# Query and key parts of a self attention stored by head feature, so that each stack row is one 16 KB piece

### Which function is being tuned?

```python
def heads(w, b):
    return (x @ w + b).reshape(bs, seq, H, HS).transpose(0, 2, 1, 3)
q = heads(Wq, bq)
k = heads(Wk, bk)
scores = jnp.einsum('bhqd,bhkd->bhqk', q, k) / SCALE
scores = jnp.where(causal_mask, jnp.float32(-1000000000000.0), scores)
probs = jax.nn.softmax(scores, axis=-1)
attn = jnp.einsum('bhqk,bhkd->bhqd', probs, v)
x = x + attn.transpose(0, 2, 1, 3).reshape(bs, seq, H * HS) @ Wm + bm
```

### Which lines change?

The columns of `Wq` and `Wk` are reordered in SBUF by four VectorE copies in the set-up, from (head, feature) to (feature, head) within each half of the heads. A partition of a computed part then holds one feature of one head, and its two halves are two neighbouring heads. `parts` gets the shape (2, 3, 128, 2, 512). A store writes one run of 2 KB from each partition; a stack row (one feature of all heads) reads one run of 16 KB, where it was 16 pieces of 1 KB. Each of the biases `bq` and `bk` is loaded by 16 small transfers in place of one. TensorE waits for the reordered weights before its first section. Beside that, `x_sums` is placed 0.001 behind its old place in the order of steps, which lets an `s_max` or `s_scores` of the same place go ahead of it, and TensorE's loop goes over all steps in place of those in which it takes part.

```diff
         if u >= 0:
-            put(u, "x_sums", u)
+            put(u + 0.001, "x_sums", u)
...
-            "parts": dram("parts", (2, 3, D, S), BF16),
+            "parts": dram("parts", (2, 3, P, C, S), BF16),
...
+        by_head = {n: pr_flat[:, i * C * D:(i + 1) * C * D].rearrange("p (k n) -> p k n", k=C)
+                   for i, n in enumerate(("Wq", "Wk"))}
...
         for n in ("Wq", "Wk", "Wv", "Wm"):
-            LOADS.append((w_self[n][:], a["L0_attn_" + n].rearrange("(c p) n -> p c n", p=P)))
+            dst = by_head[n] if n in by_head else w_self[n][:]
+            LOADS.append((dst, a["L0_attn_" + n].rearrange("(c p) n -> p c n", p=P)))
         for n in ("bq", "bk"):
-            LOADS.append((b_self[n][:], a["L0_attn_" + n].rearrange("(c p) -> p c", p=P)))
+            v = a["L0_attn_" + n].rearrange("(h c d) -> d h c", c=C, d=HS)
+            for d in range(HS):
+                LOADS.append((b_self[n][d * (H // C):(d + 1) * (H // C), :], v[d]))
...
-                                sp.dma_start(scratch["parts"][qk_, j, :, :].rearrange("(c p) s -> p c s", p=P),
-                                             part[qk_][:, j, :, :]).then_inc(stored.sem, 16)
+                                sp.dma_start(scratch["parts"][qk_, j, :, :, :], part[qk_][:, j, :, :]
+                                             ).then_inc(stored.sem, 16)
...
                                 sp.dma_start(stack[qk_][j * HS:(j + 1) * HS, :, :],
-                                             scratch["parts"][qk_, p, :, :].rearrange("(h d) s -> d h s", d=HS)
+                                             scratch["parts"][qk_, p, :, :, :]
+                                             .rearrange("(d h) c s -> d (h c) s", d=HS)
                                              ).then_inc(stacked.sem, 16)
...
+            pe.wait_ge(sems["weights_ordered"], 2 * C)
             pe.wait_ge(sems["weights_loaded"], 16 * len(LOADS))
...
-                todo = [step for step in sec.steps if step[0] not in OFF_PE]
...
-                for n, (name, i) in enumerate(todo):
+                for n, (name, i) in enumerate(sec.steps):
...
             dve.wait_ge(sems["weights_loaded"], 16 * len(LOADS))
+            for n, src in by_head.items():
+                for ch in range(C):
+                    V.tensor_copy(w_self[n][:, ch, :].rearrange("p (c d h) -> p c d h", c=C, d=HS),
+                                  src[:, ch, :].rearrange("p (h c d) -> p c d h", c=C, d=HS)
+                                  ).then_inc(sems["weights_ordered"], 1)
```

More of the change, by code:

```diff
@@ L115 @@
 COL_TILES, ROW_TILES = 2, 2
-OFF_PE = ("load", "x_base", "s_stats", "s_norm", "s_rest", "s_parts", "sc_stats", "sc_norm",
-          "l_stats", "l_norm", "l_sq", "l_qss", "l_qn", "r_stats", "r_norm", "r_best")
 PRODUCT_SIGNALS = {**PRODUCTS, "s_sums": HEADS_UP}
@@ L305, in attention_and_routing @@
             "weights_loaded", "raw_loaded", "constants_made", "weight_turned", "weight_copied", "setup_step",
-            "slots_cleared", "tables_made", "halves_made", "pads_made")}
+            "slots_cleared", "tables_made", "weights_ordered", "halves_made", "pads_made")}
         g_ready, g_taken = Tally(sem("product_ready"), n_product_signals), Tally(sem("product_taken"), n_products)
@@ L674, in cross_allowed @@
                 def cross_allowed(n):
-                    name, i = todo[n]
+                    name, i = sec.steps[n]
                     if name == "x_scores":
@@ L680, in cross_allowed @@
                             whole("l_qT", 0)
-                        if todo[n + 1][0] == "x_sums":
-                            cross_sums_allowed(todo[n + 1][1])
+                        if sec.steps[n + 1][0] == "x_sums":
+                            cross_sums_allowed(sec.steps[n + 1][1])
                         pe.wait_ge(s_done.sem, s_done.at(sec, max(SCORED[sec.kind][name, i] - NS, 0)))
@@ L694, in cross_sums_allowed @@
                     pe.wait_ge(s_done.sem, s_done.at(sec, SCORED[sec.kind]["x_scores", i]))
-                todo = [step for step in sec.steps if step[0] not in OFF_PE]
                 def cross_next(n):
-                    return n + 1 < len(todo) and todo[n + 1][0] in ("x_scores", "x_sums")
+                    return n + 1 < len(sec.steps) and sec.steps[n + 1][0] in ("x_scores", "x_sums")
                 def seen(dst, h, q, before_cross=None):
@@ L825, in _ @@
                         hp, j = divmod(i, KT)
-                        if todo[n - 1][0] not in ("s_max", "s_scores"):
+                        if sec.steps[n - 1][0] not in ("s_max", "s_scores"):
                             cross_allowed(n)
@@ L839, in _ @@
                         hp, j = divmod(i, KT)
-                        if todo[n - 1][0] not in ("s_max", "s_scores", "x_scores"):
+                        if sec.steps[n - 1][0] not in ("s_max", "s_scores", "x_scores"):
                             assert sec.kind == LAST
```

### Where does the old version spend its time?

One profiled execution on the slowest core, in us unless ns is written; L12 is line 12 of the kernel. 1 busy time (PEld: TensorE's weight loads), 2 busy tenths in 40 slices (PEclk: granted clock), 3 DMA queues, 4 the chain that ended last, 5 costly groups with the idle time before them and its releaser, 6 DMA issues. The chain is left out here.

```text
span 2304.5 us, 34733 instructions
## 1 busy us (share of the span) xinstructions
PE 1926.5 (84%) x12351; PEld 1125.7 (49%) x12351; DVE 1139.1 (49%) x2360; ACT 778.6 (34%) x1210; POOL 383.7 (17%) x387
## 2 busy tenths in 40 slices
PE   3679898999889998889898999889899399999910
PEld 2246335634553564356335634553563367767710
DVE  6614854585467448645854684467436201001012
ACT  0033452345244424533452345245337031131100
POOL 1004002400230042014002300330140100000056
PEclk9589999999999999999999999899999589999955
DMA  7405201600160025005201600160000033213045
GB/s 229 45 2 94 21 2 54 88 1 11 55 78 2 10 82 51 2 29 93 21 2 59 83 2 10 49 74 2 14 4 1 23 116 113 98 49 135 14 126 161
DMA packets 112404, 121.08 MB, mean 53 GB/s; under 512 B 9584, under 2 KB 106577, under 8 KB 112248
## 3 DMA queue, kind: packets, MB, share of 16 engines
q1 hardware_dynamic: 87232, 86.87, 18.8%
q10 hardware_dynamic: 18880, 17.48, 2.3%
q0 software_dynamic: 6144, 14.67, 2.0%
HBM read 79.04 MB, written 42.07 MB: 53 GB/s over the span
## 5 line engine op out<-in xcount | busy, mean ns | idle before, releaser
L592 ACT ACTIVATE pr_x<-psum,key_bias,k_inv 128x512 f32<-128x512 f32 x416 | 300.3, 774 | 343.5 <-PE psum L835 332.1
L1100 DVE TENSOR_TENSOR xn_x<-xn_x,pr_x 128x1024 f32<-128x1024 f32 x240 | 292.6, 1219 | 60.3 <-ACT pr_x L592 58.8
L835 PE MATMUL psum<-qT,xk 64*64 64x512 f32 x2176 | 300.7, 623 | 3.5 <-DVE sumT_x L1105 1.6
L847 PE MATMUL psum<-pr_x,xv 64*64 64x512 f32 x2176 | 285.8, 595 | 0.0
L982 DVE TENSOR_REDUCE nmax<-psum 128x1 f32<-128x512 f32 (+3 forms) x512 | 220.4, 484 | 64.2 <-PE psum L708 58.8
L576 ACT ACTIVATE pr_s<-psum 128x512 f32<-128x512 f32 x320 | 170.7, 608 | 182.7 <-PE psum L717 181.0
L1347 DVE TENSOR_TENSOR oe<-psum,b 128x512 f32<-128x512 f32 x24 | 16.6, 692 | 314.3 <-PE psum L1322 314.3
L705 PE MATMUL psum<-k_stack,q_stack 96*128 96x512 bf16 (+3 forms) x512 | 135.9, 326 | 38.2 <-DVE nmax L982 21.9
L1310 PE MATMUL psum<-xeT,w 128*128 128x384 f32 x512 | 167.3, 489 | 0.0
L1322 PE MATMUL psum<-w,hT 128*128 128x256 f32 x768 | 166.4, 379 | 0.0
L469 POOL TENSOR_TENSOR inv_r<-var_r,minus_half 128x4 f32<-128x4 f32 x8 | 8.1, 1007 | 895.1 <-DVE var_r L958 895.1
(11 more groups left out here) (213 smaller groups left out, 2707.7 us busy)
## 6 DMA issues: line engine op xcount, KB each, us to landing
w<-in_L_ffn_w SPq DMA_DIRECT2D x16, 1024.0 KB, 6.8
parts<-pr_s SPq DMA_DIRECT2D x48, 256.0 KB, 2.1
q_stack<-parts SPq DMA_DIRECT2D x48, 256.0 KB, 9.2
k_stack<-parts SPq DMA_DIRECT2D x48, 256.0 KB, 19.8
cb<-in_ctx SPq DMA_DIRECT2D x8, 1152.0 KB
expert_in<-xn_x ACTq DMA_DIRECT2D x12, 512.0 KB, 10.0
xe<-expert_in SPq DMA_DIRECT2D x8, 768.0 KB, 6.4
expert_out<-oe ACTq DMA_DIRECT2D x8, 768.0 KB, 3.7
```

Source lines behind the costliest of these rows:

```text
L592: nc.scalar.activation(pr_x[:, (2 * i + hh) % NPX, :], SX(k - 2 + hh), ACT.Exp, bias=bias, scale=k_inv[:, j * XH + h:j * XH + h + 1]).then ...
L835: mm(dst[to:to + XD, :], xk[lo:lo + XD, hp, j * P + to:j * P + to + XD], qT[lo:lo + XD, hp, :], start=True, stop=True, tile_position=(lo, to),
L847: mm(SUMS[rt][to:to + XD, :], xv[lo:lo + XD, j, 2 * hp + hh, :], pr_x[lo:lo + XD, (2 * i + hh) % NPX, :], start=j == 0, stop=j == KT - 1, ...
L1100: V.tensor_tensor(added, both_heads(i - 1) if j == 1 else added, both_heads(i), ALU.add).then_inc(tiles_added.sem, 1)
```

### How fast was the old version?

| what | value |
|---|---|
| time, median of three runs | 2306.31 us (2305.83 to 2308.47) |
| the profiled execution: its time, its span | 2306.29 us, 2304.5 us |
| TensorE matmul busy | 1926.5 us (84%) |
| VectorE busy | 1139.1 us (49%) |
| ScalarE busy | 778.6 us (34%) |
| stores of parts (`parts<-pr_s`) | 48 of 256 KB, 2.1 us from issue to landing |
| stack loads (`q_stack<-parts`, `k_stack<-parts`) | 48 of 256 KB each, 9.2 and 19.8 us |
| queue q1 | 87232 packets, 86.87 MB, 18.8% of 16 engines' span |

### Did it help?

Run time went up by 0.93%.

The changed kernel takes 2330.90 us (median of seven runs, 2327.17 to 2335.16) against 2306.31 us for the kernel before (seven runs on the same chip, 2303.16 to 2319.49): the ratio is 1.0093, with a 95% interval of 1.0068 to 1.0118. It is slower by about 0.9%, where a small gain was forecast. The ratio is estimated from all the runs and is not the quotient of the two medians, which lie 24.6 us (1.07%) apart. The profiled execution has a span of 2333.4 us, 28.9 us over the one before.

What follows compares the result with a forecast made beforehand. It took the stack loads to hold up work only at one first-section wait, and exponentials to end the joint loop. 10.4 us less 5 and some us of late loads: about 4 us gained, 2302.5 us, range 2296 to 2312.

Steps and rivals of the forecast that it cites:

- The swap changes no term of the joint sections' loop; 2 us either way: Joint sections: swapping x_sums and s_scores leaves the loop ended by the exponentials of the cross scores; allowed 2 us either way.
- With pieces of 16 KB the stack loads move twice as much a second: First section: rate about twice 99 to 116 GB/s, twelve loads land before about 71 us, TensorE's 10.4 us wait goes.
- The set-up pays 4 to 5 us for 30 small loads: Set-up: 15 more small transfers per queue, likely 7 us to issue; x and first statistics late, everything after 4 to 5 us later.
- Faster stack loads give nothing in the joint sections: Seven joint sections: the stack loads land while the cross attention runs, so faster ones gain nothing there.
- The rival: Stack loads: the 16 partitions each load writes set the rate; wait stays, set-up adds 5 us, 2311 us; slower's chance 0.24.

### Why was the prediction wrong?

The main cause of the measured outcome is the small part of the change that moves `x_sums` 0.001 later in the order of steps. The kernel before with that line alone took 2324.67 us, 19.2 us more than unchanged, and the changed kernel without that line 2311.36 us, 5.9 us more. Together that is 25.1 us, where the whole change cost 24.6. The line puts a short step of the self attention between the two steps of the cross attention that had stood side by side. It costs TensorE time in one stretch where it has none to spare, and, for the larger part, it makes the granted clock fall more often or stay down longer: 24 falls in six joint sections of the changed kernel and 25 with that line alone, 12 before.

- *The swap changes no term of the joint sections' loop; 2 us either way.* This is the step that failed. The reasoning looked at one loop, that of the first four heads, where the exponentials end each unit and TensorE waits 0.28 to 0.45 us for them. There it holds: with the order changed in those units alone, that stretch kept its 24.4 us, though TensorE was busy for 23.5 us of it in place of 22.4. In the next four heads TensorE is busy for all of the stretch's 16.54 us, and parting `x_scores` from `x_sums`, the two cross steps of a unit, by bf16 matmuls made it 17.10 us: side by side the two took 1.88 us, parted 1.02 us each and 0.15 us for the return to them.
- The larger part was no term of the sum at all: TensorE's clock. In the changed kernel a joint section spent 21 us at the granted clock of 0.50 (1.2 GHz) where it was 14. Of the 3.7 us that a section grew, 0.8 us arose in stretches at full clock (0.56 us by the order, 0.27 us with the layout); the other 2.8 or so lie in stretches where the clock fell. With the order changed in the first units alone, nothing grew at full clock, and the kernel was slower by 12.8 us all the same (2316.92 for 2304.12 us), with a mean granted clock of 0.908 to 0.917 in its eight runs for 0.921 to 0.926 in the eleven of the kernel before beside them. That the order moves the clock is shown by these runs. What in the order of matmuls makes it fall earlier or stay down is not, and stays open: before a fall at 1236 us TensorE had waited 1.45 us for ScalarE, and in the kernel before it did exactly the same at that step without a fall.
- *With pieces of 16 KB the stack loads move twice as much a second.* Mis-sized to nearly nothing: 109 GB/s became 114, the twelve loads took 27.8 us for 28.9, and TensorE's wait of 11.6 us shrank to 10.3. The way that the forecast named as its rival is what happened: the rate is set by the 16 partitions that a load writes. With the rows of each load 6 partitions apart the rate was 220 GB/s and the wait was gone. The Trainium skill, "SBUF — State Buffer", section on the DMA port swizzle, says that the rate of a transfer follows the number of SBUF's 16 ports that its partitions reach, and that 16 neighbouring partitions reach 4, for about 109 GB/s. The trace is near that, with 109 GB/s for the old pieces and 114, slightly more, for the new ones.
- *The set-up pays 4 to 5 us for 30 small loads.* Right in its mechanism and near in size: x was asked for 8.5 us later (forecast about 7), the first statistics began 5.3 us later, and the first `s_max` 3.7 us later, as the wait for the stacks was 1.3 us shorter. In the profile of the kernel without the moved line the same set-up cost less: the statistics began 3.2 us later (30.66 for 27.48) and the first `s_max` 0.1 us later.
- *Faster stack loads give nothing in the joint sections.* Right: with the rows of each load spread, loads about twice as fast (220 GB/s for 114) left the sections of the changed kernel at 218.4 us, for 218.5.
- The rival (the wait stays, the set-up's 5 us are added, 2311 us) gives the time of the change without the moved line, 2311.36 us, but partly by luck: in that kernel's profile only 0.2 of the 5.4 us more stood behind the set-up and the first wait, and 3.7 in six joint sections, where one stretch of each was 0.27 us longer. What holds that stretch was not found. The range ended at 2312, so it left nothing for the moved line.

### What carries over to other kernels?

A line that only reorders steps is a change of its own: price it in every stretch where its engine has no idle time, compare the granted clock as well, and run it apart from the rest. Two groups of small float32 quadrant matmuls that stand side by side should stay so; parting them by bf16 matmuls cost 0.25 us each time here. For a transfer into SBUF look at which partitions it writes before you lengthen its pieces: spreading 16 rows over 96 partitions gave 171 GB/s with the old 1 KB pieces, lengthening the pieces to 16 KB gave 114.

### What did the runs show of the hardware?

- The length of a piece mattered only once the partitions no longer bounded the rate: 109 to 114 GB/s with neighbouring rows, 171 to 220 GB/s with spread ones. Six loads one behind the other to six different groups of 16 partitions did not add up their groups' rates: the twelve loads of two such sets together ran at those 109 to 114 GB/s.
- A small change in the order of TensorE's work, worth nothing at full clock, changed how long the granted clock stayed at 0.50 and cost 12.8 us over seven joint sections; in three of six sections one fall lasted through a stretch of 9.40 us that took 6.44 us in five of the six sections of the kernel before (8.55 us in the sixth). A kernel whose clock falls in places has a time that depends on more than its work: the sections of the kernel before took 213.4 to 216.7 us with 10 to 17 us at 1.2 GHz.
- A load of 16 floats to 8 partitions took the queue 0.74 to 0.84 us (5.94 to 6.70 us for eight), more than the 0.60 us that a load of 64 floats had taken.
